# Attention probabilities transposed by two routes, and one PSUM bank for the query projection

**Profile.** One profiled execution on the slowest core, in us unless ns is written; L12 is line 12 of the kernel. 1 busy time (PEld: TensorE's weight loads), 2 busy tenths in 40 slices (PEclk: granted clock), 3 DMA queues, 4 the chain that ended last, 5 costly groups with the idle time before them and its releaser, 6 DMA issues. The chain is left out here.

```text
span 5348.8 us, 58165 instructions; the slowest of 8 cores (5318.9 to 5348.8 us)
## 1 busy us (share of the span) xinstructions
PE 4864.0 (91%) x23728; PEld 2243.6 (42%) x23728; DVE 1007.0 (19%) x1419; ACT 524.5 (10%) x735; POOL 189.2 (4%) x362
## 2 busy tenths in 40 slices
PE   7898888799739999999999999999989999999990
PEld 3444444344314444444444444444434444444440
DVE  0355546122250000000000000000011011111107
ACT  0344445000000000000000000000000000000000
POOL 1000000000000000000000000000000000000000
PEclk9999998899869999999999999999999999999995
DMA  9999997766454444444444444444458888888887
GB/s 150 166 180 178 173 160 156 182 156 148 123 149 73 72 78 87 89 86 83 82 87 89 89 88 83 82 85 89 89 122 217 217 226 215 211 215 213 199 211 258
DMA packets 503670, 756.23 MB, mean 141 GB/s; under 512 B 342129, under 2 KB 342130, under 8 KB 460146
## 3 DMA queue, kind: packets, MB, share of 16 engines
q0 software_dynamic: 51552, 356.54, 39.3%
q1 hardware_dynamic: 435730, 337.25, 23.0%
q10 hardware_dynamic: 16128, 58.73, 3.0%
HBM read 952.14 MB, written 77.07 MB: 192 GB/s over the span
## 5 line engine op out<-in xcount | busy, mean ns | idle before, releaser
L698 PE MATMUL ff_ps<-x2bf,gub 128*128 128x512 bf16 x5504 | 2089.2, 380 | 105.0 <-DVE x2bf L660 105.0
L703 PE MATMUL ff_ps<-x2bf,upb 128*128 128x512 bf16 x5504 | 2089.1, 380 | 0.0
L834 PE MATMUL d_ps<-hin,dwb 128*128 128x512 bf16 x4480 | 968.2, 379 | 0.0
L698 PEld LDWEIGHTS ff_ps<-x2bf,gub 128*128 128x128 bf16 x5504 | 539.2, 98 | 758.3 <-issue 110.7
L703 PEld LDWEIGHTS ff_ps<-x2bf,upb 128*128 128x128 bf16 x5504 | 539.1, 98 | 651.1 <-issue 3.4
L834 PEld LDWEIGHTS d_ps<-hin,dwb 128*128 128x128 bf16 x4480 | 438.4, 98 | 528.5
L532 PE MATMUL wo_ps<-attnT,owb 128*128 128x512 bf16 x2048 | 445.5, 381 | 32.6 <-DMA attnT<-attn_sp 32.6
L672 DVE TENSOR_TENSOR hb<-sgb,ff_ps 128x1024 bf16<-128x1024 f32 x70 | 85.5, 1221 | 1848.4 <-ACT sgb L724 1848.4
L359 PE MATMUL ps<-xown,qwb 128*128 128x512 bf16 x1728 | 422.0, 387 | 0.0
L459 ACT ACTIVATE pb<-sbs,stat 128x128 bf16<-128x128 f32 (+15 forms) x256 | 307.0, 1199 | 441.1 <-DMA ptr<-pb 224.1
L532 PEld LDWEIGHTS wo_ps<-attnT,owb 128*128 128x128 bf16 x2048 | 200.8, 98 | 277.1 <-issue 38.2
(11 more groups left out here) (105 smaller groups left out, 1343.8 us busy)
## 6 DMA issues: line engine op xcount, KB each, us to landing
hin<-h_sp SPq DMA_DIRECT2D x560, 256.0 KB, 5.8
gub<-GATE POOLq DMA_DIRECT2D x86, 1024.0 KB, 9.1
upb<-UPW POOLq DMA_DIRECT2D x86, 1024.0 KB, 15.1
dwb<-DWT POOLq DMA_DIRECT2D x80, 1024.0 KB, 10.4
owb<-OWT POOLq DMA_DIRECT2D x32, 1024.0 KB, 10.0
qwb<-QW POOLq DMA_DIRECT2D x30, 1024.0 KB, 10.8
xar<-xa_sp ACTq DMA_DIRECT2D x48, 512.0 KB, 5.1
h_sp<-hb SPq DMA_DIRECT2D x70, 256.0 KB, 11.2
```

Source lines behind the costliest of these rows:

```text
L698: e.matmul(ff_ps[:, gbase + seg * 512: gbase + (seg + 1) * 512], gub[:, j % 2, ic, :], x2bf[:, ic, seg * 512:(seg + 1) * 512], start=st, s ...
L703: mm = e.matmul(ff_ps[:, ubase + seg * 512: ubase + (seg + 1) * 512], upb[:, j % 2, ic, :], x2bf[:, ic, seg * 512:(seg + 1) * 512], start= ...
L834: mm = e.matmul(d_ps[:, ocl * NTOK + seg * 512: ocl * NTOK + (seg + 1) * 512], dwb[:, gb % 2, j - jb * JB, ocl * 128:(ocl + 1) * 128], hsr ...
```

**Old kernel.**

- median of 3 executions: 5342.16 us (5338.98 to 5343.41)
- the profiled execution: 5350.36 us, its slowest core's span 5348.8 us
- spans of the 8 cores: 5318.9 to 5348.8 us
- TensorE busy over the span: 4864.0 us (91%)
- stretch 300 to 400 us: TensorE, VectorE, ScalarE busy: 89.74, 53.04, 45.98 us
- the same stretch: granted TensorE clock, DMA share: 0.97, 0.91
- first weight load of the output projection: about 950 us

**Task.**

```python
def _L0_attn_ref(hidden_states, Wq, Wkv, Wo):    # 32 heads of 128, one K/V head, S = 2048
    q = (hidden_states @ Wq).reshape(B, S, nh, hd)
    kv = hidden_states @ Wkv
    k, v = (kv[..., :hd], kv[..., hd:])
    scores = jnp.einsum('bqhd,bkd->bhqk', q, k) * scale
    bias = slopes[:, None, None] * rel[None, :, :]
    scores = jnp.where(causal[None, None], scores + bias[None], -jnp.inf)
    probs = jax.nn.softmax(scores, axis=-1)
    attn = jnp.einsum('bhqk,bkd->bqhd', probs, v)
    return attn.reshape(B, S, H) @ Wo

x = _layernorm(x + _L0_attn_ref(x, Wq, Wkv, Wo), axis=-1)
x = _layernorm(x + _L0_ffn_ref(x, w_gate_up, w_down), axis=-1)
```

**Patch.** Units of up to 8 key blocks (t = 0 to 7) are transposed on TensorE, in the round of unit u + 2, into PSUM bank 6 seen as bf16, and VectorE copies them to `ptr` in the round of unit u + 3. Units of 9 to 16 blocks stay on the DMA. The fill uses bank 7 alone; a unit's share of it stops at the end of a half head, and ScalarE copies that half out before the exponential of the same unit. The fill is spread over 228 units, where it was 232.

```diff
@@ -107,26 +107,42 @@
     s_qk, s_exp = nc.alloc_semaphore("s_qk"), nc.alloc_semaphore("s_exp")
     s_ri = nc.alloc_semaphore("s_ri")
     s_tr, s_at = sems("tr", 4), sems("at", 2)
+    s_tp, s_te = nc.alloc_semaphore("s_tp"), nc.alloc_semaphore("s_te")
     s_pv, s_ae = nc.alloc_semaphore("s_pv"), nc.alloc_semaphore("s_ae")
 
 
     NPRE = 5
+    NPET = 8
     QB = 3
     QS = 4
     NFIL = (NH - NPRE) * 2 * IC
     NUN = 256
 
     def fill_to(u):
-        if u >= 232:
+        if u >= 228:
             return NFIL
-        goal = int(round(NFIL / 232.0 * u))
-        if u % 16 >= 14:
+        goal = int(round(NFIL / 228.0 * u))
+        if u % 16 >= 12:
             goal = max(goal, (2 * (u // 16 + 2) - NPRE) * 2 * IC)
         return min(goal, NFIL)
 
-    q_lo = [fill_to(u) for u in range(NUN)]
-    q_hi = [fill_to(u + 1) for u in range(NUN)]
+    q_lo, q_hi = [0] * NUN, [0] * NUN
+    pos = 0
+    for u in range(NUN):
+        q_lo[u] = pos
+        pos = max(pos, min(fill_to(u + 1), (pos // IC + 1) * IC))
+        q_hi[u] = pos
     q_done = [range(q_lo[u] // IC, q_hi[u] // IC) for u in range(NUN)]
+    n_pe, n_dma = [0] * (NUN + 1), [[0] * (NUN + 1) for _ in range(4)]
+    for u in range(NUN):
+        on_pe = PERM[u % 16] < NPET
+        n_pe[u + 1] = n_pe[u] + on_pe
+        for i in range(4):
+            n_dma[i][u + 1] = n_dma[i][u] + (not on_pe and u % 4 == i)
+
+    def via_pe(v):
+        return PERM[v % 16] < NPET
+
 
     width = [128 * (PERM[u % 16] + 1) for u in range(NUN)]
     wide = [w > 1024 for w in width]
@@ -189,6 +205,7 @@
             return ps[:, b * 512:(b + n) * 512]
 
         vtp = ps[:, 0:2 * 512].bitcast(BF16)
+        tp_b = ps[:, 6 * 512:7 * 512].bitcast(BF16)
 
         def qhead_evac(e, src, qh):
             i, half = qh // 2, qh % 2
@@ -232,12 +249,12 @@
             e.dma_start(bp[:, 1], BPAIR[1]).then_inc(s_bp[1], 16)
             for v in range(NUN + 16):
                 p = v // 16 - 1
-                if v < NUN:
+                if v < NUN and not via_pe(v):
                     k = PERM[v % 16] + 1
                     e.wait_ge(s_exp, v + 1)
                     if v >= 4:
                         e.wait_ge(s_pv, v - 3)
-                    if v == 0:
+                    if v < 4:
                         e.wait_ge(s_kv, 2)
                     e.dma_start_transpose(
                         ptr[:, v % 4, 0:128 * k].rearrange(
@@ -355,17 +372,32 @@
                         if ic == 0:
                             if half == 0:
                                 e.wait_ge(s_qw[i % QB], 16 * qw_cnt[i])
-                            e.wait_ge(s_qe, 2 * i + half - 1)
-                        mm = e.matmul(bank(6 + half), qwb[:, i % QB, ic, :],
+                            e.wait_ge(s_qe, 2 * i + half)
+                        mm = e.matmul(bank(7), qwb[:, i % QB, ic, :],
                                       xown[:, ic, half * 512:(half + 1) * 512],
                                       start=ic == 0, stop=ic == IC - 1)
                         if ic == IC - 1:
                             mm.then_inc(s_qmm, 1)
+                if 0 <= u - 2 < NUN and via_pe(u - 2):
+                    v = u - 2
+                    e.wait_ge(s_exp, v + 1)
+                    if n_pe[v] > 0:
+                        e.wait_ge(s_te, n_pe[v])
+                    else:
+                        e.wait_ge(s_qe, 8)
+                    for k in range(PERM[v % 16] + 1):
+                        mm = e.transpose(tp_b[:, k * 128:(k + 1) * 128],
+                                         pbuf[v % 4][:, k * 128:(k + 1) * 128],
+                                         ident[:])
+                    mm.then_inc(s_tp, 1)
                 if 0 <= u - 5 < NUN:
                     v = u - 5
                     g, c = v // 4, v % 4
                     t = PERM[v % 16]
-                    e.wait_ge(s_tr[v % 4], 16 * (v // 4 + 1))
+                    if via_pe(v):
+                        e.wait_ge(s_te, n_pe[v + 1])
+                    else:
+                        e.wait_ge(s_tr[v % 4], 16 * n_dma[v % 4][v + 1])
                     if c == 0 and g >= 2:
                         e.wait_ge(s_ae, g - 1)
                     if v == 0:
@@ -422,6 +454,14 @@
                             bp[:, p % 2, S - w + 1024:S], -1.0, stat[:, sl, 0:1],
                             ALU.add, ALU.min, stat[:, sl, 1:2]
                         ).then_inc(s_skb, 1)
+                if 0 <= u - 3 < NUN and via_pe(u - 3):
+                    v = u - 3
+                    w = width[v]
+                    e.wait_ge(s_tp, n_pe[v + 1])
+                    if v >= 4:
+                        e.wait_ge(s_pv, v - 3)
+                    e.tensor_copy(ptr[:, v % 4, 0:w],
+                                  tp_b[:, 0:w]).then_inc(s_te, 1)
                 if u >= 9 and u % 4 == 1:
                     g = (u - 9) // 4
                     e.wait_ge(s_pv, 4 * g + 4)
@@ -448,6 +488,14 @@
             for u in range(NUN):
                 w = width[u]
                 sl = u % 3
+                for qh in q_done[u]:
+                    qq = 2 * NPRE + qh
+                    e.wait_ge(s_qmm, qq + 1)
+                    if qq // 4 >= QS:
+                        e.wait_ge(s_qk, 16 * (qq // 4 - QS + 1))
+                    dst, src = qhead_evac(e, bank(7), qq)
+                    e.activation(dst, src, AF.Copy,
+                                 scale=SCALE).then_inc(s_qe, 1)
                 if wide[u]:
                     e.wait_ge(s_skb, n_wide[u])
                     m = stat[:, sl, 1:2]
@@ -455,20 +503,14 @@
                     e.wait_ge(s_ska, u + 1)
                     m = stat[:, sl, 0:1]
                 if u >= 4:
-                    e.wait_ge(s_tr[u % 4], 16 * (u // 4))
+                    if via_pe(u - 4):
+                        e.wait_ge(s_tp, n_pe[u - 3])
+                    else:
+                        e.wait_ge(s_tr[u % 4], 16 * n_dma[u % 4][u])
                 e.activation(pbuf[u % 4][:, 0:w], sbs[:, sl, 0:w], AF.Exp,
                              bias=m, scale=-1.0,
                              accum_out=srow[:, u % 16:u % 16 + 1]
                              ).then_inc(s_exp, 1)
-                if u >= 1:
-                    for qh in q_done[u - 1]:
-                        qq = 2 * NPRE + qh
-                        e.wait_ge(s_qmm, qq + 1)
-                        if qq // 4 >= QS:
-                            e.wait_ge(s_qk, 16 * (qq // 4 - QS + 1))
-                        dst, src = qhead_evac(e, bank(6 + qh % 2), qq)
-                        e.activation(dst, src, AF.Copy,
-                                     scale=SCALE).then_inc(s_qe, 1)
 
     NHRES = 16
     _hres_guard = nc.sbuf_tensor("hres", [128, NHRES, NTOK], BF16)
```

**After the run.** Slower: a run takes 1.6% more time than it did.

The changed kernel is slower: the ratio of its time to the time of the kernel before is 1.0157, with a 95% interval of 1.0118 to 1.0195. Its profiled execution took 5412.55 us, where the profiled one of before took 5350.36 us, so 62 us more; beside the median of 5342.78 us that four executions of the kernel before had next to it, it is 70 us more. The loss is under 2%, and the prediction was 5329 us with a range up to 5362 us. In its other three executions (5442.93 to 6305.82 us) one die ran at a lower granted clock, while the cores of the other die ended at 5414.7 us at the latest; the ratio takes in the shortest of the three, so this text goes by 5412.55 us, and the times of the experiments are those of executions without such a die.

The account below looks back on a forecast made before the run. TensorE was taken as attention's spine, about 88% busy, interrupted most by late DMA transposes. Terms -57 + 35 + 12 + 3 = -7 us, plus -6 for smaller waits, gave 5329 us, range 5300 to 5362.

Parts of the forecast that it names:

- the term for that wait: Attention, one transpose buffer: the widest three or four of eight units stall 0.5 us each, some 10 to 15 us if half absorbed.
- What the DMA gives back: Attention, TensorE idle before P·V for late transposed probabilities: most of 69.0 us goes, about 55 to 60.
- The further 6 us for smaller waits: Core that ends last: its smaller waits on a full DMA shrink too, adding -6 us to the sum.
- What the transposes cost: Attention, on TensorE: 16 x 36 = 576 added transposes at 0.056 us a block, 32 us, with gaps some 35.
- The Q bank: Query projection fill on one bank: 54 evacuations of 0.57 us, nearly hidden behind P·V and the next scores; 3 us.
- The strongest way to the other side: Attention: DMA waits stay by half, transposes and buffer stalls paid in full, +25 us, so 5367 us; slower had 0.24.

**Why the prediction was wrong.**

**The main cause.** The changed kernel took 5412 us, 62 us more than the 5350 us of the profiled execution before, where it was forecast 13 us faster. It lost because TensorE stood before its transposes until VectorE had copied the previous unit's transposes out of the one PSUM bank that holds them, and VectorE ran that copy behind the reduction of a later unit. Idle time of this kind was 71.6 us, in 67 waits, on the core that ended last. With the copy alone moved ahead of the reduction the kernel took 5344 us instead of 5412 us, and the wait fell to 5 us.

**The step that failed** is the term for that wait. The prediction saw the chain and put it into its sum with 12 us: reduction and copy would outlast the fill that covers them (the matmuls of the query projections of later heads) only in the widest three or four units of a round, by half a microsecond, and half of that would be absorbed. Measured: 71.6 us, and 68 us of time. The copy was even cheaper than assumed, 0.69 us for 1024 columns where 1.23 us had been the bound, so the size of the operation was not the fault. Three things were:

- The cover was counted from the wrong instant. The reduction starts only when the scores are ready, in a typical unit 0.38 us after the fill has begun, and units over 1024 columns have a second reduction of 0.35 us and more ahead of the copy. In a unit of ten key blocks the copy ended 2.78 us after the fill had begun, with 1.89 us of fill to cover it, and TensorE waited 1.04 us. It was indeed the widest four of the eight transposed units of a round that stalled behind a full fill of 7 matmuls or more, but by 0.7 us on average: 34 waits, 23.9 us, already twice the forecast. Nor was anything absorbed: with the copy moved ahead the wait fell by 67 us and the time by 68 us.
- The change itself made the cover uneven: a unit's fill stops at the end of a half head, so some units had 1 to 6 matmuls of fill and the next one up to 14. Behind such a short fill there were 20 waits, 22.2 us. One with 2 matmuls of fill stalled by 1.37 us before transposing five blocks; behind a full fill the same transposes waited 0.29 us.
- The last 28 units have no fill. There the wait was 25.5 us in 13 pieces, 2.0 us each; the prediction summed as if every unit had the fill of the middle. The granted clock was low there, 0.69, but it had been 0.63 in the kernel before, so it is no part of the loss.

**What the DMA gives back: nearly right.** Forecast 55 to 60 us less waiting before P·V, out of 69.0 us from 200 to 860 us on core 5; there 15.1 us were left, 54 us less. Over the whole attention stage it fell from 72.3 to 23.0 us on core 2, 49 us. As for time, the kernel with the copy moved ahead is 23 us faster than the one with all units back on the DMA (5344 against 5367 us), which is what is left of the relief after the transposes have been paid. The further 6 us for smaller waits did not show: score matmuls waited 23 us for VectorE in the kernel before and 29 us in the changed one, on core 2.

**What the transposes cost: right.** Forecast 0.056 us a block from the P·V rows, 32 us and some gaps. With the copy moved ahead and every transpose issued twice, the 576 more of them cost 32 us (5377 against 5344.5 us). The Trainium skill, in TensorE: Matmul & The Clock Gate, section PE-mode transpose, gives about 275 ns for a 128x128 transpose inside a kernel and says that a VectorE copy has to follow. The copy is what decided this case. The trace has 227 ns for one transpose, under that figure; back to back they cost 0.056 us each, by the run that issued them twice, and that is the figure for a sum.

**The Q bank: too small, and for another reason.** Forecast 3 us for the single bank. The whole Q half of the change (one bank for the query projection, the fill stopped at the end of a half head and spread over 228 units, the finished half copied out before the exponential) costs about 16 us: 5367 us with all units back on the DMA, against 5351 us before. The bank is not what costs: with two banks again its wait of 11 to 14 us went to zero, the DMA wait was 12 us longer on the average of the cores, and the time was 5371 us, 18 us above the kernel before. What does cost is not settled. The four further units without fill, run alone, stayed within the scatter of the kernel before. The stop at a half head was not run alone, but in every kernel with it and all units on the DMA TensorE's scores waited 5.9 to 7.9 us for VectorE while there was fill to do, and 0.2 us without it. The prediction had no term for either.

**The sum, redone from the traces.** On core 2, between the kernel before and the changed one, TensorE's waits changed by -49 us for the DMA, +72 us for the copy, +7 us for the Q bank and +5 us for VectorE before scores; with 32 us of transposes that makes 66 us, and the output projection started 65 us later. From experiment to experiment the steps are +16 us for the Q half, -23 us for the two routes of transposing with a copy that is hardly waited for, and +68 us for the place of the copy; these are differences of one row of times and prove no more than each of them does. The changed kernel and the experiments ran beside kernels before of 5343 and 5351 us, so the 68 us is uncertain by some 8 us. The strongest way to the other side, 5367 us, had the DMA waits staying by half; they did not, and the loss came from the buffer stalls, which it had put at 25 us.

**What to carry to other kernels.**

Where two engines hand a single buffer back and forth, place the instruction that frees it at the first point of its engine's queue at which its input is there; behind an instruction that itself waits for the first engine's next output, it turns two parallel queues into one. Before summing cover as an average, check the units with the least of it: the ones at a boundary and the last ones. And before blaming a wait that a trace shows, ask which wait would fill the same time if it were gone; only an experiment tells a wait that costs from one that stands in another's shadow.

**What the runs showed of the hardware.**

The copy from PSUM runs at about half a nanosecond a column: bf16, 128 columns in 0.22 us and 1024 in 0.69 us, where the f32 reductions over PSUM take 0.29 and 1.23 us. The Trainium skill, in VectorE: DVE Perf Modes, section Why PSUM operands drop a tier, says that a PSUM operand leaves at most the double rate, and none for f32; by that rule, the trace agrees, as far as two different operations can be compared: (0.69 - 0.22) / 896 columns is 0.52 ns, the reductions' (1.23 - 0.29) / 896 is 1.05 ns.

A late transfer can cost TensorE more than its own length, as one place shows. In the second round of the changed kernel P·V waited 3.75 us for the DMA, and the work after it ran slowly:

```profile
239.18 1.86 PE L406 MATMUL ps<-Vsb,ptr 128*128 128x128 bf16 x16 [3.75 <-DMA ptr<-pb]
...
244.51 5.14 PE L376 MATMUL ps<-xown,qwb 128*128 128x512 bf16 x14
```

The windows of the same core around it (columns: length, busy us of the engines, granted clock, DMA share, GB/s):

```profile
222.00:239.00 17.00, 12.14 (x102) 7.11 (x99) 4.19 (x16) 4.16 (x9) 0.53 (x1) 0.98 0.94 160
239.00:249.00 10.00, 8.65 (x38) 4.52 (x39) 3.45 (x8) 4.39 (x9) 0.00 (x0) 0.53 0.28 85
249.00:281.00 32.00, 27.55 (x196) 14.60 (x194) 20.70 (x41) 14.00 (x18) 0.53 (x1) 1.00 0.60 125
```

From 239 to 249 us the granted clock was 0.53, near the lower of the two levels (1.2 GHz), ahead of it 0.98 and behind it 1.00. The 14 fill matmuls took 5.14 us, where 14 took 3.18 us in the kernel with the copy moved ahead of the reduction. The many short waits for the copy, 46.2 us in 54 of them up to the last fill, did not do this: over that stretch the granted clock was 0.99, and it was 0.97 in the kernel before with its fewer and longer waits for the DMA (64.3 us in 29).
